# Attention: row maxima of two heads in one reduction, and PSUM banks in rotating pairs

**Profile.** How to read it: one execution, slowest core, us unless ns; L and a number is a source line. 1 busy time by engine, 2 the same in 40 slices (tenths; PEclk the granted TensorE clock), 3 DMA queues, 4 the chain that set the end, 5 groups by cost and what they waited for, 6 DMA issues and landing times. The chain is left out here.

```text
span 1648.2 us, 22417 instructions
## 1 busy us (share of the span) xinstructions
PE 1215.3 (74%) x5892; PEld 600.8 (36%) x5892; DVE 1207.6 (73%) x2132; ACT 845.1 (51%) x1287; POOL 771.7 (47%) x674
## 2 busy tenths in 40 slices
PE   5679684888888876991677985967567767776775
PEld 3445220222222216991344455932123322332332
DVE  6668683888888803552677453659799999999996
ACT  3533163777777775880122212467656555555552
POOL 3220206772000000005886161047798888888884
PEclk8789887999999997995677887999799999899998
DMA  3530066332111112442221422211000000000001
GB/s 113 176 114 1 4 206 210 100 98 63 45 44 43 22 27 84 133 123 81 69 74 62 155 59 69 81 49 32 0 1 0 1 1 1 0 0 1 0 1 51
DMA packets 133756, 98.69 MB, mean 60 GB/s; under 512 B 27247, under 2 KB 119873, under 8 KB 133665
## 3 DMA queue, kind: packets, MB, share of 16 engines
q1 hardware_dynamic: 125473, 80.86, 16.9%
q0 software_dynamic: 8192, 16.79, 3.3%
HBM read 48.89 MB, written 40.24 MB: 54 GB/s over the span
## 5 line engine op out<-in xcount | busy, mean ns | idle before, releaser
L1852 POOL TENSOR_TENSOR y_dbu<-y_du,y_bs 128x512 f32<-128x512 f32 x256 | 321.6, 1283 | 60.4 <-ACT y_bs L1932 59.6
L695 DVE TENSOR_REDUCE nmax_sb<-p_r 128x1 f32<-128x512 f32 x448 | 277.7, 681 | 54.8 <-PE p_r L566 54.4
L672 ACT ACTIVATE pr<-p_st 128x1024 f32<-128x1024 f32 x256 | 259.8, 1025 | 112.9 <-PE p_st L584 107.7
L1987 DVE TENSOR_TENSOR_SCAN y_h<-y_p_da,y_dbu 128x512 f32<-128x512 f32 x256 | 298.7, 1204 | 19.5 <-POOL y_dbu L1852 17.0
L1885 PE MATMUL y_p_y<-y_hc,ident_sb 128*128 128x512 f32 x512 | 266.0, 637 | 28.0 <-DVE y_yz L2005 16.2
L1947 ACT ACTIVATE y_p_da<-y_dl,A_neg_sb 128x512 f32<-128x512 f32 x256 | 177.0, 692 | 198.0 <-DVE y_h L1987 197.9
L566 PE MATMUL p_r<-ks_sb,qs_sb 48*128 48x512 bf16 x448 | 133.9, 396 | 72.3 <-DVE nmax_sb L695 38.0
L1885 PEld LDWEIGHTS y_p_y<-y_hc,ident_sb 128*128 128x128 f32 x512 | 97.8, 200 | 125.5 <-issue 63.6
L595 PE MATMUL p_o<-pr,va 128*32 128x512 f32 x1024 | 139.0, 615 | 0.8 <-ACT pr L672 0.4
L51 POOL DMA_INDIRECT a_table<-xn_sb,aslot_sb x96 | 93.0, 968 | 82.3 <-DMA b_table<-zeros 53.6
L584 PE MATMUL p_st<-qs_sb,ks_sb 64*128 64x512 bf16 x512 | 121.5, 389 | 3.5 <-ACT pr L672 3.1
(11 more groups left out here) (283 smaller groups left out, 2103.6 us busy)
## 6 DMA issues: line engine op xcount, KB each, us to landing
a_table<-zeros SPq DMA_DIRECT2D x1, 7168.0 KB, 27.5
axs<-a_table SPq DMA_DIRECT2D x28, 256.0 KB, 2.9
a_answers<-ay SPq DMA_DIRECT2D x28, 256.0 KB, 2.4
bw_sb<-in_L_ffn_gate_up_proj SPq DMA_DIRECT2D x1, 4096.0 KB, 14.0
q_parts<-qk_p SPq DMA_DIRECT2D x8, 384.0 KB, 2.6
k_parts<-qk_p SPq DMA_DIRECT2D x8, 384.0 KB, 3.3
qs_sb<-q_parts SPq DMA_DIRECT2D x32, 96.0 KB
ks_sb<-k_parts SPq DMA_DIRECT2D x32, 96.0 KB
```

Of the source, the lines that this page charges most:

```text
L672: nc.scalar.activation(pr[:, w % 2, 2 * x:2 * x + 2], p_st[:, x], ACT.Exp).then_inc(exp_done, 1)
L695: nc.vector.tensor_reduce(nmax[:, t, h:h + 1], p_r[:, bank("max", n)], AX.X, ALU.max, negate=True).then_inc(max_done, 1)
L1852: nc.gpsimd.tensor_tensor(dbu[:, n % 2, c], du[:, u, c], bs[:, n % 2], ALU.mult).then_inc(dbu_done, 1)
L1987: nc.vector.tensor_tensor_scan(h[:, n % 4, c], p_da[:, c], dbu[:, n % 2, c], 0.0, ALU.mult, ALU.add).then_inc(h_done, 1)
```

**Starting point.**

| what | value |
|---|---|
| median of 3 runs | 1651.45 us (1648.5 to 1656.67) |
| profiled execution | 1649.96 us, span 1648.2 us |
| first and last start of a maxima reduction in attention | 207.0 and 573.3 us |
| stretch of 363 to 416 us: VectorE, TensorE, ScalarE busy | 46.49, 45.94, 39.31 of 53.00 us |
| maxima reductions (448), all | 277.7 us busy, 681 ns each |
| exponentials (256), all | 259.8 us busy, 1025 ns each |

**Task.**

```python
def _L0_attn_ref(x, W_qkv, b_qkv):
    H = 16
    qkv = (x @ W_qkv + b_qkv).reshape(B, D, 3, H, p).transpose(2, 0, 3, 1, 4)
    q, k, v = (qkv[0], qkv[1], qkv[2])
    scores = jax.nn.softmax(jnp.einsum('bhip,bhjp->bhij', q, k), axis=-1)
    out = jnp.einsum('bhij,bhjp->bhip', scores, v)
    return out.reshape(B, D, N)
...
x = x + _L0_attn_ref(xn, ...) + _L0_ffn_ref(xn, ...)
x = x + _L1_attn_ref(...) + _L1_ffn_ref(...)
```

**Patch.** Two tiles of maxima scores, of two heads, now lie in neighbouring banks, and one reduction reads both (128 x 2 x 512) and writes two columns of the maxima. Three pairs of banks, instead of three single banks and two pairs, are taken in turn by a pair of maxima tiles and a pair of transposed scores; a bank pair is thus released by the reduction or the exponential three places earlier in that order. The transposes of the maxima and of the outputs share one bank of their own. The order of TensorE's matmuls within a unit is as before: a pair of maxima, a pair of transposed scores, twice, and then the products.

```diff
 def bank_order():
 
     order = []
-    for w in range(4 * T):
-        order += [("max", 4 * w + n) for n in range(4)]
...
+    for p in range(PAIRS):
+        order += [("max", p), ("st", p)]
     return order + [None] * (-len(order) % TURNS)
...
-        p_st = ps("p_st", [P, 2, 2, L])
-        p_r = ps("p_r", [P, TURNS, L])
+        p_r = ps("p_r", [P, TURNS, 2, L])
         p_o = ps("p_o", [P, L])
...
+        p_x = ps("p_x", [P, L])
+        p_to = p_x[:].rearrange("p (t g c) -> p t g c", t=T, g=4)
+        p_nm = p_x[0:3 * HH, 0:L // 2].bitcast(BF16)
...
+            def taken(b, kind, p):
+
+                if isinstance(b, int) and (b < 0 or kind == "max" and b >= B - 1):
                     return None
                 if kind == "max":
...
+                    return max_done, (b + 1) * PAIRS + PAIRS + p + 1
+                return exp_done, b * PAIRS + p + 1
...
+            def max_scores(b, u, p):
+
+                wait_bank(b - 1, "max", p)
+                for e in range(2):
+                    j, _, t, _ = max_place(2 * p + e)
+                    q, k = (x[e * ROWS:e * ROWS + SR, u, j] for x in (qs, ks))
+                    nc.tensor.matmul(p_r[:, bank("max", p), e], q[:, t * P:(t + 1) * P], k, start=True, stop=True).then_inc(s_done, 1)
...
-                if y == 0 and not (first and w == 0):
-                    pe.wait_ge(exp_done, b * (2 * UNITS) + 2 * w + x - 1)
...
+            def scores(b, u, p):
+
+                w, x = p // 2, p % 2
+                g, t = w // T, w % T
+                wait_bank(b, "st", p)
+                for y in range(2):
+                    q, k = (z[y * ROWS:(y + 1) * ROWS, u, 2 * g + x] for z in (qs, ks))
+                    last = nc.tensor.matmul(p_r[:, bank("st", p), y], k[:, t * P:(t + 1) * P], q, start=True, stop=True)
+                last.then_inc(st_done, 1)
...
-                    for x in range(2):
-                        for n in range(2 * x, 2 * x + 2):
-                            if more:
-                                max_scores(b + 1, 1 - u, 4 * w + n)
-                        for n in range(2 * x, 2 * x + 2):
-                            scores(b, u, w, n, first)
+                    for p in range(2 * w, 2 * w + 2):
+                        if more:
+                            max_scores(b + 1, 1 - u, p)
+                        scores(b, u, p)
...
-            def maxima(b, n):
-                _, _, t, h = max_place(n)
-                dve.wait_ge(s_done, b * SCORES + n + 1)
-                nc.vector.tensor_reduce(nmax[:, t, h:h + 1], p_r[:, bank("max", n)], AX.X, ALU.max,
+            def maxima(b, p):
+                _, _, t, h = max_place(2 * p)
+                dve.wait_ge(s_done, b * SCORES + 2 * p + 2)
+                nc.vector.tensor_reduce(nmax[:, t, h:h + HQ + 1:HQ], p_r[:, bank("max", p)], AX.X, ALU.max,
                                         negate=True).then_inc(max_done, 1)
```

More of the change, by code:

```diff
@@ L360, with bank @@
 TURNS = 3
+PAIRS = 2 * 4 * T
 def bank_order():
     order = []
-    for w in range(4 * T):
-        order += [("max", 4 * w + n) for n in range(4)]
[L368 to L375, removed]
+    for p in range(PAIRS):
+        order += [("max", p), ("st", p)]
     return order + [None] * (-len(order) % TURNS)
 BANK_ORDER = bank_order()
-def bank(kind, n):
-    return BANK_ORDER.index((kind, n)) % TURNS
+def bank(kind, p):
+    return BANK_ORDER.index((kind, p)) % TURNS
 def attention(nc, A, R):
@@ L533, in _, with wait_bank @@
         def _(pe):
[L534 to L538, removed]
+            def taken(b, kind, p):
+                if isinstance(b, int) and (b < 0 or kind == "max" and b >= B - 1):
                     return None
                 if kind == "max":
[L541 to L548, removed]
-                for back in range(1, len(BANK_ORDER) // TURNS):
[L550 to L556, removed]
+                    return max_done, (b + 1) * PAIRS + PAIRS + p + 1
+                return exp_done, b * PAIRS + p + 1
+            def wait_bank(b, kind, p):
+                at = BANK_ORDER.index((kind, p))
+                for back in range(1, len(BANK_ORDER) // TURNS):
+                    before, q = (b, at - back * TURNS) if at >= back * TURNS else (b - 1, at - back * TURNS + len(BANK_ORDER))
+                    found = BANK_ORDER[q] and taken(before, *BANK_ORDER[q])
                     if found:
@@ L568, in turn_max @@
             def turn_max(b, hf, opening=False):
                 pe.wait_ge(parts_done, b * 2 + hf + 1)
-                if not opening:
-                    wait_bank(b - 1 + hf, "nm", hf)
+                if hf == 0 and not opening:
+                    pe.wait_ge(at_done, b * 4 - 2)
+                elif hf == 1 and isinstance(b, int) and b == 0:
+                    pe.wait_ge(nmT_kept, 1)
+                elif hf == 1:
+                    pe.wait_ge(at_done, b * 4 - 1)
                 for t in range(T):
-                    last = nc.tensor.transpose(p_nm(hf, opening)[:, t * P:(t + 1) * P], nmp[:, t].rearrange("p c h -> p (c h)"),
+                    last = nc.tensor.transpose(p_nm[:, t * P:(t + 1) * P], nmp[:, t].rearrange("p c h -> p (c h)"),
@@ L575, in turn_max @@
                                                R["identb"][:])
                 last.then_inc(nmT_done, 1)
-            def scores(b, u, w, n, first):
-                g, t, x, y = w // T, w % T, n // 2, n % 2
-                if y == 0 and not (first and w == 0):
-                    pe.wait_ge(exp_done, b * (2 * UNITS) + 2 * w + x - 1)
[L583 to L586, removed]
+            def scores(b, u, p):
[6 more added lines that the diff above has]
+                last.then_inc(st_done, 1)
@@ L597, in products, with turn_out @@
                 last.then_inc(pv_done, 1)
-            def turn_out(b, g):
+            def turn_out(b, g, more=True):
                 pe.wait_ge(o_kept, b * 4 + g + 1)
-                wait_bank(b + 1 if g == 3 else b, "out", g)
+                if g == 2 and more:
+                    pe.wait_ge(nmT_kept, b * 2 + 3)
+                elif g == 3 and more:
+                    pe.wait_ge(nmT_kept, b * 2 + 4)
+                elif g == 0 and isinstance(b, int) and b == 0:
+                    pe.wait_ge(nmT_kept, 2)
+                else:
+                    pe.wait_ge(at_done, b * 4 + g)
                 for t in range(T):
-                    last = nc.tensor.transpose(p_r[:, bank("out", g), t * P:(t + 1) * P], os_t[:, t::T], R["ident"][:])
+                    last = nc.tensor.transpose(p_x[:, t * P:(t + 1) * P], os_t[:, t::T], R["ident"][:])
                 last.then_inc(to_done, 1)
@@ L634, in batch @@
                     if w % T == 1 and w > T:
-                        turn_out(b, w // T - 1)
+                        turn_out(b, w // T - 1, more)
                     if w == UNITS // 2 + 3 and more:
@@ L649, in _ @@
             products(B - 1, 1, UNITS - 1, False)
-            turn_out(B - 1, 3)
+            turn_out(B - 1, 3, False)
         @block.scalar
@@ L657, in keep_max @@
                     act.wait_ge(nm_out, (b * 2 + hf) * 16)
-                nc.scalar.activation(nmT[:], p_nm(hf, first and hf == 0), ACT.Copy).then_inc(nmT_kept, 1)
+                nc.scalar.activation(nmT[:], p_nm, ACT.Copy).then_inc(nmT_kept, 1)
             def keep_out(b, g, first=False):
@@ L671, in batch @@
                             act.wait_ge(pv_done, b * UNITS + w - 1)
-                        nc.scalar.activation(pr[:, w % 2, 2 * x:2 * x + 2], p_st[:, x], ACT.Exp).then_inc(exp_done, 1)
+                        nc.scalar.activation(pr[:, w % 2, 2 * x:2 * x + 2], p_r[:, bank("st", 2 * w + x)], ACT.Exp).then_inc(exp_done, 1)
                     if w == 0 and not first:
@@ L701, in split_max @@
                 part = [nmp[:, :, c] for c in range(3)]
-                dve.wait_ge(max_done, b * SCORES + (hf + 1) * (SCORES // 2))
+                if isinstance(b, int) and b == 0:
+                    dve.wait_ge(max_done, (hf + 1) * (SCORES // 2))
+                else:
+                    dve.wait_ge(max_done, b * PAIRS + PAIRS + (hf + 1) * (PAIRS // 2))
                 steps.add(nc.vector.tensor_copy(part[0], m))
@@ L716, in normalize @@
                     dve.wait_ge(at_done, b * 4 + g)
-                nc.vector.reciprocal(rden[:], p_to(g)[:, :, :, HD]).then_inc(b_dve_r, 1)
+                nc.vector.reciprocal(rden[:], p_to[:, :, :, HD]).then_inc(b_dve_r, 1)
                 dve.wait_ge(b_dve_r, b * 4 + g + 1)
                 nc.vector.tensor_tensor(at[:, u].rearrange("p (e j) t c -> p j e (t c)", e=2)[:, 2 * g:2 * g + 2],
-                                        p_to(g)[:, :, :, 0:HD].rearrange("p t g c -> p g t c"),
+                                        p_to[:, :, :, 0:HD].rearrange("p t g c -> p g t c"),
                                         rden[:].rearrange("p t g -> p g t").unsqueeze(3).to_broadcast([P, 4, T, HD]),
@@ L728, in batch @@
                     if more:
```

(4 more changed lines are left out.)

**Estimate beforehand.** A loop between VectorE and TensorE, neither engine alone, was taken as the bound. Longer units +34 to +50 us, less 6 for splitting and an unnumbered first-batch deduction, were taken as +27: 1678 us, range 1660 to 1698.

**Effect.** Run time went up by 1.2%.

| what | before | after |
|---|---|---|
| median | 1651.53 us (1648.5 to 1656.67, 4 runs) | 1670.75 us (1670.52 to 1675.01, 4 runs) |
| profiled execution | 1649.96 us, span 1648.2 us | 1670.59 us, span 1668.8 us |
| first and last start of a maxima reduction in attention | 207.0 and 573.3 us | 206.2 and 596.7 us |
| 363 to 416 us: VectorE, TensorE, ScalarE busy | 46.49, 45.94, 39.31 us | 40.70, 37.43, 35.73 us |
| maxima reductions, all | 448, 277.7 us, 681 ns each | 224, 263.7 us, 1220 ns each |

The kernel became slower: ratio 1.0119, 95% interval 1.0089 to 1.0149, 19.2 us by the medians. The granted TensorE clock was 1.00 (the 2.4 GHz level) from 310 to 521 us in both profiles, so in this stretch it takes no part.

A forecast was written before the change was run, and what follows sets the result against it.

The forecast's parts named there:

- the longer unit: VectorE-TensorE loop in attention: 0.3 to 0.45 us more per unit, +34 to +50 us in all.
- a further deduction, without a number, for the first batch: First of the seven batches: partly waits for transfers anyway; the total was then taken as +27 us.
- two heads make one reduction of about 1.21 us: VectorE's maxima reductions: one of 1024 elements takes about 1.21 us; VectorE alone needs 2.27 us per unit instead of 2.48.
- the loop stays and holds 3.0 to 3.15 us: VectorE-TensorE loop: second transposed scores wait for the whole first reduction, so a unit takes 3.0 to 3.15 us, against 2.70.
- splitting the maxima would come back: Units that split the maxima: splitting fits VectorE's longer idle time, returning about 0.45 us twice a batch, 6 us.
- The count of batches: Attention: the longer unit counts for 16 units in seven batches, making +34 to +50 us.
- The way to the other side: TensorE issues next maxima early, VectorE never idles: unit 2.27 us, kernel near 1603 us; faster by over 0.5% given 0.13.

**Why the prediction was right.**

The forecast was a loss of 27 us, 1678 us, in a range of 1660 to 1698; 1670.75 us was measured. The direction and the mechanism held; one term was sized too large. Some of the closeness is luck. The forecast's own terms, 34 to 50 us for the longer unit less 6 for the splitting of the maxima, give 28 to 44; 27 came from a further deduction, without a number, for the first batch. Attention itself ended 24.0 us later, and 3.4 us came back behind it, which nobody forecast.

**The main cause.** In the new rotation the second pair of transposed scores of a unit takes the banks of the unit's first maxima, so it starts only when both heads of that pair are reduced; the products and the next unit's maxima stand behind it in TensorE's program order. Before, the matching point waited for one head, 0.68 us. The unit grew from 2.70 to 3.06 us. Adding only such a wait to the kernel before, with its short reductions and its own banks for the scores, gave a unit of 3.08 us and a kernel of 1684.4 us (2.0% slower); keeping the new banks but reducing each head by itself gave 3.12 us and 1679.5 us. So it is the wait for both heads, and not the long instruction as such. The wait alone cost more than the change (34.2 us against 19.2); something else in the change gives a part back, and some of it is the splitting of the maxima, which is nearly free in the changed kernel and as long as before with the wait alone.

**The step that two heads make one reduction of about 1.21 us, and VectorE alone would need 2.27 us for a unit,** was right in size: one takes 1.22 us, and two take 2.36 us, begun 1.14 us apart. Its sum does not come out, though: 0.60 us per 512 elements plus 0.08 is 1.28 us for 1024, and four times 0.60 leaves VectorE nothing to save. The 512 further elements cost 0.54 us (1.22 less 0.68), not 0.60, so the figure was better than its reason. So the merging saves VectorE about 0.06 us per pair, from two starts 0.60 us apart to one of 1.14 us (2.36 less the 1.22 of the second). The Trainium skill, "Vector Engine (DVE) Microarchitecture Reference", section 5.2 "Measured stream behaviour on trn2", gives 1.0417 ns per column plus about 75 ns per instruction when instructions queue. By that, the estimate is 0.61 and 1.14 us; the traces agree (0.60 and 1.14 us), here with PSUM as the source.

**The step that the loop stays and holds 3.0 to 3.15 us** was right: 1.22 of reduction and 0.06 to the scores (1.28 together), 0.32 to the products, 1.00 to the next maxima, 0.46 to the next reduction make 3.06 us.

**The step that splitting the maxima would come back** was right: that unit was at least 0.45 us longer than the others (3.15 to 3.41 against 2.70 us) and now is nearly equal to them (3.05 to 3.16 against 3.06), about 0.9 us per batch or a little more.

**The count of batches was the mis-sized term.** The loss was taken over seven batches, +34 to +50 us, with a vague remark that the first of them partly waits for transfers. In the traces the first batch and a third cost nothing: VectorE's stop for transfers shrank from 23.77 to 19.43 us, and near 297 us both kernels had come equally far. The remaining stretch, 276.0 us before, is about 5.66 batches of 48.79 us (the mean of four intervals between the additions of attention's output, 352.01 to 547.16 us), which became 53.0 us (355.36 to 567.34 us). The loss is 4.2 us per batch and 23.6 us in all.

**What stays open.** 16 units of 0.36 us less 0.92 us would be 4.8 us per batch; 4.2 were measured. Unit by unit, from 330 to 524 us, the traces show where the rest is: the units with no splitting grew by 0.29 to 0.36 us, the two with one changed by between +0.01 and -0.35, and three batches came to 4.35 to 4.67 us; in the fourth a unit that was 4.22 us before (424.84 to 429.06) became 0.97 shorter, which leaves 3.1. The 3.4 us that came back behind attention, in unchanged code, are not explained. That code took 1031.1 us before and 1031.2 with the wait alone, 1027.7 in the changed kernel and also with each head reduced by itself there, 1029.8 with the maxima matmuls moved ahead, so the gain may go with the changed kernel and not be scatter; no run tells why.

**The way to the other side**, VectorE never idle and 1603 us, did not come about: VectorE idled 0.70 us of each steady unit. An order that issues the next maxima ahead of the products did not reach it either (1671.5 us), since in many units those maxima then wait for an exponential (20.4 us between 310 and 520 us), while the scores still waited 36.3 us there for reductions. The Trainium skill, "PSUM — Partial Sum Buffer", section "Specifications (TRN2)", states 8 banks per partition of 512 FP32 values; the kernel's three pairs, the products' bank and the transposes' bank are eight, so a fourth pair would have no place. One pair for the maxima and two for the scores would fit in the same eight, with long reductions and no scores behind them; that was not tried, so whether it would be faster is open.

**What to carry to other kernels.**

Before merging two instructions into one, look for who waits for the first of them: the merged one releases its buffers only when both are done, and where that release lies in a loop of two engines, the longer wait lands in the loop. Here the release came 0.54 us later, and the unit grew by 0.36, as the way from the release to the products was 0.22 us shorter than before (0.38 against 0.60); the 0.06 us saved per pair on VectorE, which idled in every unit, gained nothing. When buffers are pooled among several uses, write down for each taker whom it now waits for, and add up the circle; five durations from the timeline before gave the new unit here to within 0.1 us (3.0 to 3.15 against 3.06). When an order is altered to break a circle, add up every other circle that the new order closes, too.

**What the runs showed of the hardware.**

A reduction over two neighbouring PSUM banks runs on without a break that shows: 1.22 us for 1024 elements against 0.68 us for 512, that is 0.54 us for 512 more, and 1.14 us from one to the next. The two matmuls of a pair, on different rows of the array (48 of 128 rows each), start within 0.01 us of each other, so a pair of 512 columns costs about 0.22 us (402.69 to 402.92 us in the changed kernel).
